# A graph network kernel: a tile's own rows transposed by DMA instead of by TensorE

## The diff under test

The four products by which TensorE turned a tile, their PSUM buffer, the float16 identity and ScalarE's copy are gone. SP now reads the tile's rows from `h_dram` by a transposing DMA straight into `root_t`, which has three buffers in place of two. It is issued two slots after the job that frees the buffer, but not before slot 34 of the layer (49 + 28 in layer 0); in each layer the first one waits until all rows of the layer's input are in device memory. The PSUM room that is freed doubles `ps_proj`, so that a projection waits for the reader of the job two before. Some small buffers of the preparation are laid into `sums_t` to make room.

```diff
-TURN_AT, ROOT_AT, Y_AT, SQRT_AT = -8, -5, 4, 10
+TURN_FIRST, TURN_FROM, TURN_AFTER, Y_AT, SQRT_AT = NT + 28, 34, 2, 4, 10
+ROOTS = 3
...
+def turn_slot(n):
+
+    layer, order = JOBS[n].layer, JOBS[n].order
+    free = JOBS[n - ROOTS].slot + TURN_AFTER if n >= ROOTS else 0
+    return max(free, layer * SLOTS + (TURN_FROM if layer else TURN_FIRST) + order)
+
+
+TURN_AT = {turn_slot(n): JOBS[n] for n in range(len(JOBS))}
...
-        self.root_t = sb("f_root_t", [P, 2, 2, KH, P], F16)
+        self.root_t = sb("f_root_t", [P, ROOTS, 2, KH, P], F16)
...
-        self.ps_root = ps("f_ps_root", [P, 2, KH, P])
-        self.ps_proj = ps("f_ps_proj", [P, 2, D])
+        self.ps_proj = ps("f_ps_proj", [P, 2, 2, D])
...
-        def turn(job):
-
-            wait(pe, self.root_out, job.n)
-            for k in range(KH):
-                for part in range(2):
-                    last = nc.tensor.matmul(self.ps_root[:, part, k, :],
-                                            self.hp[:, job.layer % 2, job.tile, part, k * P:(k + 1) * P],
-                                            sh.ident16[:], start=True, stop=True)
-            last.then_inc(self.turned, 1)
-
         def project(job):
...
-            wait(pe, self.y_done, job.n)
+            wait(pe, self.y_done, job.n - 1)
...
-            for side, own in enumerate((sums, self.root_t[:, job.even])):
+            for side, own in enumerate((sums, self.root_t[:, job.n % ROOTS])):
                 if side == 1:
-                    pe.wait_ge(self.root_out, job.n + 1)
+                    pe.wait_ge(self.root_in[job.n % ROOTS], 16 * (job.n // ROOTS + 1))
                 for i, (part, w_part) in enumerate(PRODUCTS):
                     for k in range(KH):
-                        last = nc.tensor.matmul(self.ps_proj[:, side, :], own[:, part, k, :],
+                        last = nc.tensor.matmul(self.ps_proj[:, job.even, side, :], own[:, part, k, :],
...
-            if now - ROOT_AT in JOB_AT:
-                job = JOB_AT[now - ROOT_AT]
-                act.wait_ge(self.turned, job.n + 1)
-                wait(act, self.proj_done, job.n - 1)
-                nc.scalar.activation(self.root_t[:, job.even], self.ps_root[:], ACT.Copy).then_inc(self.root_out, 1)
...
+        def turn(job):
+
+            if job.n == 0:
+                sp.wait_ge(prep.total_ready, 1)
+            if job.order == 0:
+                sp.wait_ge(self.h_out, 16 * (NT // PT + NT * job.layer))
+            wait(sp, self.proj_done, job.n - ROOTS + 1)
+            sp.dma_start_transpose(self.root_t[:, job.n % ROOTS].rearrange("p c k n -> p (c k) n"),
+                                   self.h_dram[job.layer][job.tile * P:(job.tile + 1) * P, :]
+                                   ).then_inc(self.root_in[job.n % ROOTS], 16)
+
         def jobs(now):
+            if now in TURN_AT:
+                turn(TURN_AT[now])
```

More of the change, by code:

```diff
@@ L100, in __init__ @@
         self.ident = mem.sb("ident", [P, P])
-        self.ident16 = mem.sb("ident16", [P, P], F16)
         self.ones = mem.sb("ones", [P, P])
@@ L467 @@
 TAIL = max(JOB_AT) - LAYERS * SLOTS + 24
-assert len(JOB_AT) == len(JOBS)
+assert len(JOB_AT) == len(JOBS) == len(TURN_AT)
+assert all(slot < job.slot for slot, job in TURN_AT.items())
 assert all(JOBS[layer * NT + PAIR_JOBS[layer][p] - 1].slot - layer * SLOTS < slot
@@ L568, in __init__ @@
         self.w_in = sem("f_w_in")
-        self.turned = sem("f_turned")
-        self.root_out = sem("f_root_out")
+        self.root_in = [sem(f"f_root_in{b}") for b in range(ROOTS)]
         self.proj_done = sem("f_proj_done")
@@ L695, in body @@
                 now = layer * SLOTS + slot
-                if now - TURN_AT in JOB_AT:
-                    turn(JOB_AT[now - TURN_AT])
                 for c in chunks_at(layer, slot):
@@ L842, in neighbours @@
                 dve.wait_ge(self.proj_done, n + 1)
-                nc.vector.scalar_tensor_tensor(out=y, in0=self.ps_proj[:, 0, :],
+                nc.vector.scalar_tensor_tensor(out=y, in0=self.ps_proj[:, b, 0, :],
                                                scalar=self.c_sum[:, layer, job.tile:job.tile + 1],
@@ L848, in own @@
                 dve.wait_ge(self.y_part, n + 1)
-                nc.vector.scalar_tensor_tensor(out=y, in0=self.ps_proj[:, 1, :],
+                nc.vector.scalar_tensor_tensor(out=y, in0=self.ps_proj[:, b, 1, :],
                                                scalar=self.c_root[:, layer:layer + 1], in1=y, op0=ALU.mult,
@@ L1040, in __init__ @@
         self.w_scale = sb("p_w_scale", [P, LAYERS])
[L1041 to L1045, removed]
         self.first_dst = sb("p_first_dst", [P, WC])
-        self.start_base = sb("p_start_base", [P, WC])
-        self.start_f = sb("p_start_f", [P, WC])
         self.start_i = sb("p_start_i", [P, WC], I32)
@@ L1078, in __init__ @@
         self.low_bits, self.bits, self.lo = (columns(part, first) for part in (low_bits, bits, lo))
+        small = fast.sums_t[:].rearrange("p c k n -> p (c k n)")
+        stats, mv, dev, rstd, shift, self.start_base, self.start_f = carve(
+            small, [(2 * PT * 6, F32), (2 * PT * 2, F32), (2 * PT, F32), (2 * PT, F32), (2 * PT, F32), (WC, F32), (WC, F32)])
+        self.stats, self.mv = (part.rearrange("p (b t e) -> p b t e", b=2, t=PT) for part in (stats, mv))
+        self.dev, self.rstd, self.shift = (columns(part, 2) for part in (dev, rstd, shift))
         work = fast.hp[:, 1].rearrange("p t c d -> p (t c d)")
@@ L1092, in __init__ @@
         self.banks = [fast.ps_gather[:, b].rearrange("p k n -> p (k n)") for b in range(2)] + [
-            fast.ps_root[:].rearrange("p c k n -> p (c k n)"), fast.ps_proj[:].rearrange("p s d -> p (s d)")]
+            fast.ps_proj[:, b].rearrange("p s d -> p (s d)") for b in range(2)]
         self.count_ps = self.banks[3][:, 2 * P:2 * P + WC * (GD + 1)]
@@ L1159, in sync @@
         sp.dma_start(self.heads_t, self.heads_in_dram).then_inc(self.heads_in, 16)
-        sp.dma_start(self.start_base[:], self.starts).then_inc(self.heads_in, 16)
+        sp.dma_start(self.start_base, self.starts).then_inc(self.heads_in, 16)
         sp.dma_start(self.gb, self.vectors[:, 4:6, :]).then_inc(self.gb_in, 16)
@@ L1189, in gpsimd @@
         pool.wait_ge(self.made, 4)
-        nc.gpsimd.tensor_copy(sh.ident16[:], sh.ident[:]).then_inc(self.made, 1)
         nc.gpsimd.memset(sh.ones[:], 1.0).then_inc(self.made, 1)
@@ L1211, in gpsimd @@
         nc.gpsimd.memset(self.place, 0.0).then_inc(self.made, 1)
-        pool.wait_ge(self.made, 10)
+        pool.wait_ge(self.made, 9)
         for q in range(GD):
@@ L1226, in turn @@
             last.then_inc(self.turned, 1)
-        pe.wait_ge(self.made, 7)
+        pe.wait_ge(self.made, 6)
         pe.wait_ge(self.lo_ready, 1)
@@ L1259, in place_degrees @@
     def place_degrees(self, pe):
-        pe.wait_ge(self.made, 10 + GD * GD)
+        pe.wait_ge(self.made, 9 + GD * GD)
         pe.wait_ge(self.group_deg_ready, 1)
@@ L1354, in find_starts @@
             link(nc.vector.tensor_tensor(self.below, self.heads_t, wide(self.first_dst[:], WC, NEAR), ALU.is_lt))
[L1355 to L1360, removed]
+            link(nc.vector.tensor_reduce(self.start_f, self.below, AX_X, ALU.add))
+            link(nc.vector.tensor_scalar(self.start_f, self.start_f, -1.0, 0.0, ALU.add, ALU.max))
+            link(nc.vector.scalar_tensor_tensor(out=self.start_f, in0=self.start_f, scalar=2.0 * STEP,
+                                                in1=self.start_base, op0=ALU.mult, op1=ALU.add))
+            link(nc.vector.tensor_scalar_min(self.start_f, self.start_f, 2.0 * (EPAD - P)))
+            nc.vector.tensor_copy(self.start_i[:], self.start_f).then_inc(self.starts_ready, 1)
         def first_scale():
@@ L1442, in vector @@
             if it == 3:
-                dve.wait_ge(self.made, 9)
+                dve.wait_ge(self.made, 8)
                 dve.wait_ge(self.copied, 4)
```

## What the kernel has to compute

```python
def _sage_conv(x, src, dst, Wl, bl, Wr, num_nodes):
    msg = x[src]
    agg = jax.ops.segment_sum(msg, dst, num_segments=num_nodes)
    deg = jax.ops.segment_sum(jnp.ones((src.shape[0],), x.dtype), dst, num_segments=num_nodes)
    mean = agg / jnp.maximum(deg, 1.0)[:, None]
    return jnp.einsum('nd,od->no', mean, Wl) + bl + jnp.einsum('nd,od->no', x, Wr)
...
x = _layernorm(x + layer_0(relu(layernorm(x) * gamma + beta)))
h = relu(_sage_conv(x, ...)); h = relu(_sage_conv(h, ...)); h = _sage_conv(h, ...)
x = _layernorm(x + h)
```

## Baseline

| | |
|---|---|
| time, median of 3 runs | 2033.22 us (2032.32 to 2035.52) |
| profiled execution, its own time | 2036.22 us |
| its span | 2034.4 us |
| TensorE busy | 1911.0 us (94%) |
| VectorE busy | 1043.8 us (51%) |
| ScalarE busy | 472.3 us (23%) |
| GpSimd busy | 1322.3 us (65%) |
| granted TensorE clock, mean | 0.984 |
| DMA moved | 439.95 MB, mean 216 GB/s |
| chain of waits, TensorE's share | 89% |

### Profiler output for the unedited kernel

The page is one execution under the profiler, slowest core; times in us unless marked ns, Lnnn a source line. Parts: engine busy times, 40 slices in busy tenths (PEclk is TensorE's granted clock), DMA queues, the critical chain, the costliest instruction groups (busy, mean ns, idle before and its releaser), DMA issues.

```text
span 2034.4 us, 54175 instructions
## 1 busy us (share of the span) xinstructions
PE 1911.0 (94%) x22424; PEld 1712.4 (84%) x22424; DVE 1043.8 (51%) x3838; ACT 472.3 (23%) x949; POOL 1322.3 (65%) x1358
## 2 busy tenths in 40 slices
PE   1588999999998899999999999999999999999997
PEld 0357999999997699999999799999999898999996
DVE  6867878888884333333333233343343244454444
ACT  3753555555552000111011010011011011111111
POOL 4215777777771477777773677777772777777770
PEclk9988999999998899999999999999999999999999
DMA  9636676676765656766664666665674576676671
GB/s 297 143 121 235 195 244 217 199 254 196 254 211 189 222 193 232 249 216 211 247 223 164 225 229 205 241 245 199 233 249 172 183 257 240 218 267 242 222 262 49
DMA packets 142562, 439.95 MB, mean 216 GB/s; under 512 B 28240, under 2 KB 91472, under 8 KB 134384
## 3 DMA queue, kind: packets, MB, share of 16 engines
q1 hardware_dynamic: 72528, 256.80, 33.8%
q0 software_dynamic: 69792, 179.65, 29.3%
HBM read 342.17 MB, written 87.75 MB: 211 GB/s over the span
## 4 chain that ended last, share of the span: by engine, by line
PE 89%; DMA 5%; DVE 3%; ACT 2%; POOL 1%; issue 1%; SPq 0%; DVEq 0%; POOLq 0%
PE f_ps_agg L683 61%; PE f_ps_proj L652 12%; PE f_ps_gather L671 9%; PE f_ps_build L593 4%; DMA f_msg<-f_h_dram,chunk_src 2%; PE f_ps_root L632 2%; DMA f_res<-in_x_dram 1%; DMA f_hp<-f_res 1%; ACT f_a L604 1%; POOL f_a L1196 1%; DMA f_res<-f_x_dram 1%; ACT f_hp L1293 1%; PE f_ps_gather L1245 1%; ACT f_hp L1299 0%; DVE f_hot_key L616 0%
## 5 line engine op out<-in xcount | busy, mean ns | idle before, releaser
L812 POOL DMA_INDIRECT f_msg<-f_h_dram,chunk_src x1308 | 1281.2, 980 | 600.0 <-issue 277.8
L683 PE MATMUL f_ps_agg<-f_a,f_hp 128*128 128x256 f16 x11760 | 1536.6, 274 | 0.6 <-ACT f_a L604 0.6
L683 PEld LDWEIGHTS f_ps_agg<-f_a,f_hp 128*128 128x128 f16 x11760 | 1054.5, 98 | 105.3 <-ACT f_a L604 1.0
L825 DVE TENSOR_SCALAR f_hot_dst<-iota,chunk_dst 128x82 f16<-128x82 f16 (+38 forms) x1308 | 328.4, 265 | 321.0 <-PE f_ps_gather L671 314.6
L671 PE MATMUL f_ps_gather<-f_hot_dst,f_msg 128*128 128x83 f16 (+40 forms) x6432 | 397.4, 187 | 25.9 <-DMA f_msg<-f_h_dram,chunk_src 21.5
L671 PEld LDWEIGHTS f_ps_gather<-f_hot_dst,f_msg 128*128 128x128 f16 x6432 | 359.1, 97 | 52.7 <-issue 29.2
L604 ACT ACTIVATE f_a<-f_ps_build 128x392 f16<-128x392 f32 x480 | 234.9, 497 | 228.4 <-PE f_ps_build L593 217.1
L843 DVE SCALAR_TENSOR_TENSOR f_y<-f_ps_proj,f_c_sum,vec 128x256 f32<-128x256 f32 x196 | 94.4, 482 | 327.6 <-PE f_ps_proj L652 327.6
L747 ACT ACTIVATE f_root_t<-f_ps_root 128x512 f16<-128x512 f32 x196 | 116.5, 594 | 554.8 <-PE f_ps_root L632 549.5
L593 PE MATMUL f_ps_build<-f_hot_key,f_hot_lo 128*128 128x196 f16 x960 | 198.7, 263 | 21.3 <-ACT f_a L604 14.4
L616 DVE TENSOR_TENSOR f_hot_key<-iota_wide,key_t 128x392 f16<-128x392 f16 x480 | 169.8, 354 | 28.3 <-PE f_ps_build L593 26.7
(11 more groups left out here) (120 smaller groups left out, 738.0 us busy)
## 6 DMA issues: line engine op xcount, KB each, us to landing
f_a<-f_a_dram SPq DMA_DIRECT2D x45, 3136.0 KB
f_a_dram<-f_a SPq DMA_DIRECT2D x15, 3136.0 KB, 11.6
f_msg<-f_h_dram,chunk_src POOLq DMA_INDIRECT x1308
f_h_dram<-f_hp SPq DMA_DIRECT2D x147, 128.0 KB
f_hp<-in_x_dram SPq DMA_DIRECT2D x7, 896.0 KB, 16.5
f_hp<-f_res POOLq DMA_DIRECT2D x7, 896.0 KB, 12.0
f_h_dram<-f_hp SPq DMA_DIRECT2D x7, 896.0 KB
f_res<-in_x_dram SPq DMA_DIRECT2D x49, 128.0 KB
```

Source lines behind the costliest of these rows:

```text
L683: last = nc.tensor.matmul(self.ps_agg[:, strip.slot, k, :], self.hp[:, strip.layer % 2, h, part, k * P:(k + 1) * P], self.a_sb[:, strip.sl ...
L812: pool.indirect_dma_start(out=self.msg[:, m % RING, :], out_offset=None, in_=self.h_dram[layer], in_offset=bass.IndirectOffsetOnAxis(ap=sh ...
L825: nc.vector.tensor_scalar(self.hot_dst[:, m % HOT_RING, 0:CHUNK_WIDTH[c]], sh.iota[:, 0:CHUNK_WIDTH[c]], sh.chunk_dst[:, c:c + 1], None, A ...
```

## Measured

Run time went down by 0.61%.

The changed kernel takes 2021.98 us (median of 4 runs, 2020.65 to 2022.59); the kernel before, run beside it, 2032.77 us (2031.54 to 2035.52). The ratio, estimated from all fast runs and not the quotient of the two medians, is 0.9939, with a 95% interval of 0.9927 to 0.9951. So the change makes the kernel 11 us faster by the medians (10 to 15 us by the interval), not 41. The profiled execution took 2021.83 us, with a span of 2020.1 us.

The account below looks back on a forecast made before the run. The prediction took TensorE to bound the kernel. From 2033 us it took 41 for the turns and 4 for the projection wait, and added 4 for slower transposing and longer gather waits: 1992 us, range 1975 to 2065.

Parts of the forecast that it names:

- the 41 us: Whole kernel: removing 196 turns of 0.22 us saves 43 us, less 2 us for turns standing in waits.
- The step that failed: Three later layers: TensorE, busy 96 to 99%, works back to back, so an instruction taken out shortens the kernel.
- longer waits and slower transposing together: Added cost over the kernel: 4 us for slower transposing and longer waits for gathers, which were 21.5 us.
- The size of a turn: The four products turning a tile on TensorE: they hold it 0.22 us, although the printed length is 0.39.
- The first job: Transposing DMAs on SP's queue: issued some 20 slots of about 1.05 us ahead, enough behind one 11.6 us load.
- The price of a transfer: Each 128 KB transposing DMA: 0.5 us of all DMA engines, 93 us in all, share 0.05 atop 0.62.
- The way to the other side: Transposing DMAs ten times as slow add 0.46 to share 0.62; DMA engines bound, about 2200 us; slower 0.25.
- The projection wait: Mostly between layers: two output buffer pairs remove a 9.7 us wait; 4 us counted, as the next wait inherits it.

## Review

### Why the prediction was wrong

The forecast was 1992 us; 2021.98 us was measured. The direction was right; 30 of the 41 us did not come. A turn is, in what follows, the four products by which TensorE turned one tile; a strip is one of the 15 parts that a layer's aggregation falls into, a slot is one step of a strip, 735 to a layer, and a gather is the DMA by which GpSimd brings in the 128 scattered rows of one chunk of edges.

**The cause, outright.** The change took 38.7 us of work from TensorE, and only 11 us of them reached the end, because in the later layers TensorE was not the only engine at its limit. GpSimd issues 327 gathers a layer, one every 1.25 us without a break, 410 us in a row, and must then wait some 38 us for the layer's last rows to be stored; these two make a layer of about 449 us in the kernel before, and 446 to 448 in the changed one. With nearly every second chunk brought in by a DMA that ScalarE issues instead, the changed kernel took 1998.75 us and the kernel before 2031.64, so with GpSimd relieved the same change is worth 32.9 us instead of 11; in layers 1 and 2 together it gained 20.0 us instead of 8.0, of 21.8 that the turns held. In layer 3 a second cause stood beside it: the transposing DMAs delayed the residual rows, so that TensorE waited 6.2 us for VectorE there. That layer took 449.7 us in the changed kernel, 445.8 with GpSimd relieved, and 445.2 with the transfers left out from the fourth tile on.

**The step that failed** was the first: "nearly all of its work there stands back to back, so an instruction taken out of its stream shortens the kernel". TensorE was 96 to 99% busy, and that shows that little held it up; it does not show that nothing would hold it up if it came 2% earlier. In layer 0, where TensorE also builds A, the rule held: past the first jobs 9.5 us were gained of some 10.2. In layers 1 to 3 together 9.9 us were gained of 32.7. There TensorE's wait for gathered rows grew from 13.7 us to 26.8, where the forecast's sum had 4 us for longer waits and slower transposing together. The trace of the kernel before had the sign: GpSimd's gathers followed each other at 1.26 us on the mean with never more than 0.31 us between them, and what TensorE waited for longest in these layers was gathered rows.

**The size of a turn** was right: 0.22 us between the start of the four products and the start of the next ones. Strips without a wait became shorter by 0.45, 0.67 or 0.89 us, with two, three or four turns in them.

**The first job** was missed. The forecast had the transposing DMAs issued some 20 slots of 1.05 us ahead. The first one has its place only eight slots ahead of its job (49 + 28 against 49 + 36), and in the trace it is issued when the job is already due, behind 4160 KB of stores in the same queue. TensorE waited 16.0 us for it. That replaced 7.8 us of waits for gathers that had stood there, and the kernel stood 5.8 us behind the kernel before at the end of the second strip. With the three first transfers issued ahead of the stores the wait vanished and 6.4 us were back at that point, of which 3.4 were left at the end of the profiled execution (2017.25 us, median); no run shows where the rest went. The slot was misread too: a later layer has 735 of them in some 450 us, so one takes 0.61 us. It did no harm, as TensorE waited for no other tile's own rows.

**The price of a transfer** was put at half of what it is: 0.5 us of all DMA engines for a tile, 1.0 measured. With the share of the gathers' own packets, which also grew, from 29.3% to 35.0% of the span, the DMA share of the later layers rose by 0.17 and not by 0.05. For the time it hardly matters in this kernel. With the transfers left out from the fourth tile on the kernel took 2018.33 us, and with plain copies of the same bytes in their place 2016.96 us, so by the medians they cost the kernel some 4 to 5 us, which the intervals do not set apart from nothing. That this is near the 4 us of the sum is luck: the gathers held TensorE up either way, and what the transfers cost with GpSimd relieved no run shows. The way to the other side that the forecast named, DMA engines that bound the kernel, did not come about: their share rose to 0.80, not above 1.

**The projection wait**, a projection's wait for VectorE to read the output of the tile before, 9.7 us in all, did vanish, as the second pair of output buffers let it; but where its longest part of 7.4 us had stood, at 641 us between layers 0 and 1, TensorE now waits 5.7 us, at 640 us, for a selection matrix of VectorE. The forecast gave 4 us for it, which no run isolates.

**What is open.** With both the first transfers early and the later ones left out the kernel took 2012.07 us, so the two together are worth 10 us by the medians while GpSimd issues every gather. Even with GpSimd relieved, layer 3 gained 5.8 us of 10.9. VectorE waits longer there for residual rows: 73.8 us in the changed kernel and 70.2 with GpSimd relieved, against 41.4 before, 41.6 with the transfers left out and 52.5 with plain copies. So the transposing DMAs make that wait; whether they delay the rows on the DMA engines or by the time for which they hold SP is open, and no run has GpSimd relieved and the transposing DMAs gone together. The relief also put rows that lie together in the place of scattered ones, so the split between GpSimd's own work on a gather and the scattered reading rests on the constant 1.25 us, not on a run of its own.

### What to carry to other kernels

An engine that is 96% busy can still share the critical path with one that is 65% busy: look for a stream of equal instructions at a constant distance with only "issue" between them, and add the break at each stage boundary, before an instruction on the busy engine is priced as time. Price the removal stage by stage, each with the slack of the next chain, and not as a sum over the kernel. And place a new transfer by what stands ahead of it in its queue, above all the first one.

### What the runs showed of the hardware

A transposing DMA of a 128 x 512 float16 tile costs the DMA engines more than twice a plain one. q1's share is 43.5% with 196 of them and 34.2% with 3: 0.093 x 2020 us / 193 = 0.97 us of all 16 engines each. As a plain copy it is (0.380 - 0.342) x 2017 / 193 = 0.40 us. The packets are 544 for a tile, (249178 - 144186) / 193, against 138, (170778 - 144186) / 193. These shares were taken beside the kernel's other traffic. The gathers' own packets also took longer beside the transposing DMAs, 35.0% of the span for 179.65 MB, where it was 30.1% without and 29.8% with plain copies. The Trainium skill, "Advanced Engine Details and Errata", section "X-Bar Transpose (TRN2)", states that transposing DMAs are as fast as regular ones. For this shape the measurement differs, and it decides: 0.97 us against 0.40.

SP was held 1.20 us by a transposing DMA (median of 196; behind the two stores the first three took 12.04 us together), and 0.32 us (median) by the plain copy in its place.

GpSimd's gathers of 128 rows of 1 KB started every 1.25 us, 0.95 us busy and 0.30 us between, at a DMA share of 0.63 and of 0.80 alike.

The granted clock was 0.50 from 170 to 181 us of the changed kernel, where TensorE ran no product; around that wait TensorE worked for 6.0 us at the low level, and for 6.9 at the same place in the kernel before.
